# Gate logits computed with the experts on the partitions, then turned back to tokens

### What does this kernel compute?

```python
t = _layernorm(x).reshape(-1, DIM)             # 2048 x 256
scores = jax.nn.softmax(t @ gate_w.T, axis=-1) # gate_w: 16 x 256
weights, indices = jax.lax.top_k(scores, TOP_K)
y = jnp.zeros_like(t)
for e in range(N_EXPERTS):
    w_e = jnp.sum(jnp.where(indices == e, weights, 0.0), axis=-1)
    y = y + _swiglu(t, w1[e], w3[e], w2[e]) * w_e[:, None]
z = _swiglu(t, sw1, sw3, sw2)
x = x + _layernorm((y + z).reshape(shape))
```

### What does the change do?

"gate" becomes two matmuls per quarter (one per half of the features): 128 x 16 gate columns are the weights and 512 tokens move, so that the logits land as 16 x 512 in a bank. ScalarE copies them to `gate_rows`, a part of `rings` that is free by then. A new stage "gate_turn", between "gate" and "softmax", turns the four chunks back with transposes from 16 x 128 to 128 x 16, into the same bank. The softmax and all behind it are as before, one step later in the skewed order.

```diff
+        gate_rows = rings[0:E, ring_end + T:ring_end + 2 * T]
...
-        routing = ["x_stat", "x_norm", "turn", "gate", "softmax", "pick"]
+        routing = ["x_stat", "x_norm", "turn", "gate", "gate_turn", "softmax", "pick"]
...
+                elif name == "gate":
+                    act.wait_ge(gate_rows_ready, q + 1)
+                    act.activation(gate_rows[:, t], bank[2 + q][0:E, :], ACT.Copy).then_inc(gate_rows_copied, 1)
                 elif name == "softmax":
                     act.wait_ge(sm_in, q + 1)
                     act.activation(probs[:, g, :], probs[:, g, :], ACT.Exp).then_inc(sm_out, 1)
...
                     pe.wait_ge(tr_copied, (k + 1) * H)
+                    for h in range(H):
+                        ins = pe.matmul(bank[2 + q][0:E, :], gatew_sb[:, h, :], feat_a[:, h, t], start=h == 0, stop=h == H - 1)
+                    ins.then_inc(gate_rows_ready, 1)
+                elif name == "gate_turn":
+                    pe.wait_ge(gate_rows_copied, q + 1)
                     for j in range(CQ):
                         c = q * CQ + j
-                        for h in range(H):
-                            ins = pe.matmul(logits[q][:, j, :], feat_a[:, h, c * P:(c + 1) * P], gatew_sb[:, h, :],
-                                            start=h == 0, stop=h == H - 1)
+                        ins = pe.transpose(logits[q][:, j, :], gate_rows[:, c * P:(c + 1) * P], ident[0:E, 0:E])
                     ins.then_inc(gate_ready, 1)
```

More of the change, by code:

```diff
@@ L186, in sandwich_kernel @@
         ffn_ready = sem("ffn_ready")
+        gate_rows_ready, gate_rows_copied = sem("gate_rows_ready"), sem("gate_rows_copied")
         gate_ready, sm_in, sm_out = sem("gate_ready"), sem("sm_in"), sem("sm_out")
```

### What does the profiler show before the change?

One profiled execution on the slowest core, in us unless ns is written; L12 is line 12 of the kernel. 1 busy time (PEld: TensorE's weight loads), 2 busy tenths in 40 slices (PEclk: granted clock), 3 DMA queues, 4 the chain that ended last, 5 costly groups with the idle time before them and its releaser, 6 DMA issues.

```text
span 808.0 us, 10393 instructions
## 1 busy us (share of the span) xinstructions
PE 659.8 (82%) x2923; PEld 420.0 (52%) x2925; DVE 566.3 (70%) x1118; ACT 544.9 (67%) x1245; POOL 440.3 (54%) x382
## 2 busy tenths in 40 slices
PE   3936999999991629369999999936899899999860
PEld 2324655555551414145555565526676577777640
DVE  6265999999989493749999999987721244443356
ACT  2769999999967866789999999863133122222234
POOL 0034999999985050249999999943077000000572
PEclk9957999999996668769999999975699899999995
DMA  5021454445420000024445354333022333332234
GB/s 158 5 67 40 139 140 132 142 128 144 135 79 1 1 0 5 16 69 134 135 134 155 119 156 129 114 118 45 1 97 105 98 104 104 104 104 85 84 105 143
DMA packets 57934, 76.27 MB, mean 94 GB/s; under 512 B 8320, under 2 KB 39328, under 8 KB 57888
## 3 DMA queue, kind: packets, MB, share of 16 engines
q1 hardware_dynamic: 54816, 67.33, 28.7%
q0 software_dynamic: 3072, 8.39, 3.3%
HBM read 56.82 MB, written 18.87 MB: 94 GB/s over the span
## 4 chain that ended last, share of the span: by engine, by line
PE 50%; ACT 23%; DVE 11%; POOL 10%; issue 3%; DMA 2%; POOLq 0%; SPq 0%; ACTq 0%; DVEq 0%
PE bank L1017 17%; ACT rings L746 10%; ACT rings L756 8%; PE bank L1007 8%; PE bank L1054 7%; POOL x_sorted L865 4%; DVE st L335 3%; PE bank L1062 3%; PE bank L1063 3%; PE bank L905 2%; DVE tok_a L374 2%; PE bank L908 2%; POOL tok_a L874 2%; POOL w_sb L874 2%; POOL arena L847 2%
## 5 line engine op out<-in xcount | busy, mean ns | idle before, releaser
L832 POOL TENSOR_TENSOR arena<-arena,rings 128x512 f32<-128x512 f32 x256 | 321.5, 1286 | 31.4 <-DVE arena L503 27.7
L503 DVE TENSOR_TENSOR_SCAN arena<-rings,bank 128x512 f32<-128x512 f32 x256 | 294.1, 1198 | 17.7 <-ACT rings L756 10.1
L1017 PE MATMUL bank<-arena,ident 128*128 128x512 f32 x512 | 261.9, 597 | 0.0
L1007 PEld LDWEIGHTS bank<-ident,rings 128*128 128x128 f32 x1024 | 130.2, 144 | 144.7 <-issue 119.5
L746 ACT ACTIVATE rings<-tok_a,b_tok 128x256 f32<-128x256 f32 x448 | 191.0, 496 | 0.4 <-ACT tok_a L706 0.4
L756 ACT ACTIVATE rings<-arena,a_sb 128x512 f32<-128x512 f32 x256 | 169.1, 709 | 0.0
L1007 PE MATMUL bank<-ident,rings 128*128 128x128 f32 x1024 | 158.4, 280 | 11.3 <-ACT rings L746 10.9
L874 POOL DMA_INDIRECT tok_a<-y_sorted,slot_u x16 | 15.3, 956 | 132.9 <-DMA y_sorted<-rings 128.3
L1017 PEld LDWEIGHTS bank<-arena,ident 128*128 128x128 f32 x512 | 78.7, 192 | 6.0 <-issue 3.8
L808 ACT ACTIVATE silu<-bank 128x176 f32<-128x176 f32 x47 | 14.9, 318 | 91.9 <-PE bank L1054 91.9
L847 POOL TENSOR_TENSOR arena<-arena,feat_a 128x512 f32<-128x512 f32 x8 | 18.7, 2356 | 91.9 <-DVE arena L395 91.9
(11 more groups left out here) (135 smaller groups left out, 857.2 us busy)
## 6 DMA issues: line engine op xcount, KB each, us to landing
rings<-c_rows SPq DMA_DIRECT2D x128, 256.0 KB, 3.3
w_sb<-w SPq DMA_DIRECT2D x18, 352.0 KB, 4.3
x_sorted<-zeros SPq DMA_DIRECT2D x47, 128.0 KB, 3.3
rings<-x_sorted SPq DMA_DIRECT2D x47, 128.0 KB, 2.0
y_sorted<-rings SPq DMA_DIRECT2D x47, 128.0 KB, 1.7
arena<-w SPq DMA_DIRECT2D x1, 2304.0 KB, 9.0
residual<-x SPq DMA_DIRECT2D x4, 512.0 KB, 6.7
out<-residual SPq DMA_DIRECT2D x8, 256.0 KB, 2.2
```

The source lines that it names most:

```text
L503: dve.tensor_tensor_scan(state[:, u % STATE_RING, :], abar[:, u % ABAR_RING, :], bank[u % B_RING][:, :], 0.0, ALU.mult, ALU.add).then_inc( ...
L832: pool.tensor_tensor(s, s, crep[:, k % CREP_RING, :], ALU.mult).then_inc(hc_ready, 1)
L1007: ins = pe.transpose(bank[u % B_RING][:, j * P:(j + 1) * P], v_ring[:, s % V_RING, j, h * P:(h + 1) * P], ident[:, :])
L1017: pe.matmul(ysum_of[b % 2][h][:, :], ident[:, :], state[:, u % STATE_RING, :], start=n == 0, stop=n == N - 1).then_inc(state_free, 1)
```

### How fast was the old version?

| | |
|---|---|
| time, median of three runs | 809.59 us |
| the profiled execution's own time, its span | 809.76 us, 808.0 us |
| TensorE (matmul), VectorE, ScalarE, GpSimd busy, share of the span | 82%, 70%, 67%, 54% |
| TensorE's granted clock, 545 to 572 us (share of full speed) | 0.50 |
| TensorE's granted clock, 572 to 578 us, 578 to 590 us | 0.59, 0.86 |
| one ScalarE copy of a 128x512 quarter into `feat_a` (L684) | 0.60 us |
| a "turn" of one quarter, eight transposes (L891), at the clock of 0.50 and of 1.00 | 1.97 us, 1.09 us |
| 16-column transposes with 32 input partitions (L1033), one, middle | 0.27 us |

### Faster or slower?

Change in run time: +0.23%.

The kernel became slightly slower: 811.36 us against 809.29 us (medians of 36 runs each), a ratio of 1.0023 with a 95% interval of 1.0017 to 1.0029. The profiled execution took 810.77 us, with a span of 808.7 us.

A forecast was written before the change was run, and what follows sets the result against it. The prediction took TensorE's half-clock gates and turns to bound the kernel where the change acts. Counts starting 0.7 us later, less up to 0.4 us given back, made net about +0.5 us: 810.2 us, range 807.6 to 814.6.

The forecast's parts named there:

- VectorE's picks taking over the path: Last quarter's logits reach VectorE near 568, 3.5 us earlier, but the gain is not kept; counts start 0.7 us later.
- The gate is no cheaper at half clock, and the clock doubles with the first one: TensorE's gates: first takes 3.35 us at half clock, no less than before; the other three about 1.9 us each.
- The strongest way to the other side: 16 gate columns leave TensorE's clock low: gates 3.4 us, counts near 583.5, 6 us later, 816 us; slower overall 0.26.
- The extra stage delays the first exponential: ScalarE copies the third gate at about 564.9, then loads the table for 1.28 us; VectorE's first pick begins near 566.5.
- Four picks instead of two lie in the path: On VectorE, four picks and the softmaxes between take twice 5.76, 11.5 us; counts start at about 578.0.
- the last term: TensorE's row-counting matmuls, at full clock, may give back up to 0.4 us.

### Why the prediction held, and what was mis-sized

The measured 811.36 us lies inside the range of 807.6 to 814.6 us, and the main mechanism, VectorE's picks taking over the path, was the predicted one; the point, 810.2 us, was 1.2 us too low. The sum came to 0.5 us of loss (0.06%), and 1.9 us were measured (0.23%): one of its terms had the wrong sign.

**Main cause.** The change frees TensorE, and the time freed does not reach the end, because VectorE's queue of picks now sets when the row counts start; the idle TensorE then falls to half clock and runs the counts, two short matmuls, about 1 us slower. The last logits are ready 4.7 us earlier (13.95 against about 18.6 us after the second quarter's transposes begin), yet VectorE takes them at 18.53 against 18.67 us, and the counts start at 24.28 us against 24.43 us in a first profiled execution and at 25.19 us in a second. TensorE stood idle for 7.78 us before them, they ran at a granted clock of 0.50 instead of 1.00, and from their start to VectorE's copy they took 2.12 us instead of 1.17 us. With twelve fill-in matmuls, whose result nobody reads, ahead of the counts these took 1.16 us again, and the kernel 809.04 us (0.9993 of the kernel before, where the change alone gives 1.0023).

**The gate is no cheaper at half clock, and the clock doubles with the first one.** The prediction took both from matmuls of the same width in the second scan's projection (3.35 us, then 1.90 us). Measured: the first gate took 2.75 us in one execution and 3.60 us in another, the next three 1.89 us each; 3.60 us is the gate wholly at the lower clock, where the old gate took 3.43 us. Before the change, gates with 128-wide weights and 16 moving columns kept TensorE busy from 552.8 to 571 us, and the granted clock stayed at 0.50 throughout. On the chip's behaviour the Trainium skill, "TensorE: Matmul & The Clock Gate" (Part 1: The HAM clock gate), says that the throttled state is the default and that activity of TensorE releases it. The trace agrees for the 512-column gates (1.2 GHz when the first began, 2.4 GHz behind it); for the 18 us before the change, in which TensorE was busy and the clock stayed at 0.50, it does not.

**The strongest way to the other side**, that 16 gate columns would not raise the clock and the time would be 816 us, did not occur.

**The extra stage delays the first exponential.** Predicted: ScalarE loads the exponential's table only behind the copy of the third gate, and the first pick begins near 566.5 us, 13.7 us after the second quarter's transposes start. Measured: the copy ended at 563.15 us, the load stood at 563.16 us, and the first pick began 12.91 us after that start (13.80 us in the second profiled execution). The two differ by the moment at which the clock rose in the first gate, which no row of the kernel before could tell; that the forecast came so near is in part luck. With the table loaded before the gates, first pick and counts both came 1.4 us earlier, counted from the third quarter's transposes, and the kernel took 809.72 us (ratio 1.0000). The Trainium skill, "ScalarE: Activation LUTs" (Table sets: the hidden batching unit), advises to batch functions by table set and gives about 2.7 us for a load; here the load took 1.28 us, and from the copy's end to the exponential's start (564.46 us) it was 1.31 us, so the measurement decides.

**Four picks instead of two lie in the path.** Predicted: 11.5 us from the first pick to the counts. Measured: 11.37 us (564.75 to 576.12). Without the division in each pick (sum, reciprocal, product; 0.72 us) the changed kernel's counts started 2.9 us earlier, four times 0.72 us. Those of the kernel before started only 1.1 us earlier, when its first shared experts on TensorE ended; there VectorE stood idle for the last gate's logits, so only the picks behind them lay in the path.

**What failed** is the last term: "the counting matmuls may give back up to 0.4 us at full clock". There was nothing to give back, since before the change they ran at a granted clock of 1.00 already; now they run at 0.50 and lose about 0.95 us. The prediction's own sum had the last logits at 568 us and the counts at 578 us, with little for TensorE to do between, and it did not ask what that does to the clock, although the profile of before shows it at 0.50 from 545 us on, behind 9.55 us in which TensorE stood idle. With the counts at half clock the sum would have been 0.7 + 0.95 = 1.65 us, inside the measured 1.4 to 2.3 us.

**What stays open.** The traces place 0.8 us (first profiled execution) and 1.7 us (second) of the loss at the counts, and the two differ by the moment at which the clock rises in the first gate. The measured 1.9 us (1.4 to 2.3 us) may hold up to about a microsecond that lies behind the scatter, where the changed kernel's two profiles show 223.95 us and the kernel before 223.04 us; other kernels with the same instructions there spread from 222.2 to 223.2 us, and single executions do not settle it. One part of it follows a pattern that is not explained: the last store ahead of the gathers took 2.50 to 2.60 us in the two profiles of the changed kernel and in the one without the division, and 1.70 us in both kernels with fill-in matmuls and in the kernel before. Nor is it explained why the two remedies gained more by the ratios (2.4 us with the fill-in matmuls, 1.9 us with the early table) than their traces place at the counts (1.0 and 1.4 us).

### What carries over to other kernels?

When an engine is freed, follow the queue that takes over: here four picks of about 2.6 us each on VectorE, two of which had been hidden behind TensorE's gates, became the path, and their start hung on a table load of 1.28 us that had not mattered before. Then look at what the freed engine does next on the path: a short matmul after 8 us of idle TensorE ran at half clock, and twelve fill-in matmuls in the gap were worth about 1 us at that place. An added stage in a skewed order also moves what stands behind it: here the first exponential came to stand behind the copy of the third gate, although TensorE's part had become shorter.

### What did the runs show of the hardware that was not expected?

TensorE's clock rose during or right behind the first gate with 16 weight columns and 512 moving columns (2.75 us in one execution, 3.60 us in another), while 18 us of turns and of gates with 128 weight columns and 16 moving columns left it at 0.50. Two short matmuls behind 7.8 us of idle TensorE ran at 0.50 and took 2.12 us up to their reader; behind fill-in matmuls they took 1.16 us. A 16x512 copy on ScalarE took 0.59 us, as long as a 128x512 copy (0.60 us). ScalarE's copies stood between exponentials without a new table load (the load at 563.16 us was the only one up to 571 us, with copies in between).
